# Attention B: smaller square blocks on GpSimd, and roots and arctangents of ScalarE joined over two pairs of tiles

## The edit

`beside_clips`, the width of GpSimd's early blocks, becomes 23 x 128 = 2944 columns instead of 3072. With eight of them the early part ends at column 23552 instead of 24576, and the two later blocks are 4096 and 3072 columns instead of 4096 and 2048. `squares_of` is computed from this list: for pairs 0 to 7 it gave blocks 2, 3, 4, 6, 7, 8, 9, 10 before, and gives 2, 3, 5, 6, 7, 9, 10, 10 now. In heads 1 to 15 ScalarE takes the roots of pairs (0,1), (2,3), (4,5) in one instruction each of 8192 columns, and pairs 6 and 7 singly; a joined instruction waits for what its last pair needs. In all heads the arctangents are taken in four instructions of 8192 columns instead of eight of 4096.

```diff
--- before.py
+++ after.py
@@ -1640,11 +1640,12 @@
             run_of = {i: r for r, tiles in enumerate(runs) for i in tiles}
             run_after = {p: [r for r, tiles in enumerate(runs) if tiles[0] // 2 == p] for p in range(PAIRS)}
             n_runs, n_bank_parts = len(runs), len(bank_parts)
-            beside_clips, pair_cols = 3 * T // 2, 2 * T
+            beside_clips, pair_cols = 23 * P, 2 * T
             early = [(k * beside_clips, (k + 1) * beside_clips) for k in range(PAIRS)]
             by_pool = (NT - 1) * T
             squares = early + [(c, min(c + pair_cols, by_pool)) for c in range(PAIRS * beside_clips, by_pool, pair_cols)]
             squares_of = [next(k + 1 for k, (_, c1) in enumerate(squares) if c1 >= min((p + 1) * pair_cols, by_pool)) for p in range(PAIRS)]
+            root_groups = [(0, 1), (2, 3), (4, 5), (6,), (7,)]
             with ExitStack() as ctx:
                 def sem(name):
                     return ctx.enter_context(nc.semaphore("ab_" + name))
@@ -1895,19 +1896,25 @@
 
                     @block.scalar
                     def _(act):
-                        def root_pair(head, p):
-                            pair = flat(2 * p, 2 * p + 1)
-                            rest = pair if head == 0 else f[:, NT - 1, :] if p == PAIRS - 1 else None
+                        def root_pairs(head, pairs):
+                            tiles = flat(2 * pairs[0], 2 * pairs[-1] + 1)
+                            rest = tiles if head == 0 else f[:, NT - 1, :] if pairs[-1] == PAIRS - 1 else None
                             if rest is not None:
 
-                                act.wait_ge(neg_ready, head * NT + 2 * p + 2)
+                                act.wait_ge(neg_ready, head * NT + 2 * pairs[-1] + 2)
                                 nc.scalar.activation(rest, rest, ACT.Square).then_inc(self_squared, 1)
 
-                                act.wait_ge(self_squared, p + 1 if head == 0 else PAIRS + head)
+                                act.wait_ge(self_squared, pairs[-1] + 1 if head == 0 else PAIRS + head)
                             if head > 0:
 
-                                act.wait_ge(squared, (head - 1) * len(squares) + squares_of[p])
-                            nc.scalar.activation(pair, pair, ACT.Abs_reciprocal_sqrt, bias=1.0, scale=-1.0).then_inc(rooted, 1)
+                                act.wait_ge(squared, (head - 1) * len(squares) + squares_of[pairs[-1]])
+                            nc.scalar.activation(tiles, tiles, ACT.Abs_reciprocal_sqrt, bias=1.0, scale=-1.0).then_inc(rooted, len(pairs))
+
+                        def arctangents(head, pairs):
+
+                            act.wait_ge(c_taken, number(head, "numerators", (pairs[-1] + 1) * per_pair))
+                            tiles = flat(2 * pairs[0], 2 * pairs[-1] + 1)
+                            nc.scalar.activation(tiles, tiles, ACT.Arctan).then_inc(arctaned, len(pairs))
 
                         def log_run(head, run):
                             tiles = flat(runs[run][0], runs[run][-1])
@@ -1934,12 +1941,10 @@
                                                  accum_out=ncol[:, i:i + 1]).then_inc(f_ready, 1)
 
                         for h in range(H):
-                            for p in range(PAIRS):
-                                root_pair(h, p)
-                            for p in range(PAIRS):
-
-                                act.wait_ge(c_taken, number(h, "numerators", (p + 1) * per_pair))
-                                nc.scalar.activation(flat(2 * p, 2 * p + 1), flat(2 * p, 2 * p + 1), ACT.Arctan).then_inc(arctaned, 1)
+                            for pairs in [(p,) for p in range(PAIRS)] if h == 0 else root_groups:
+                                root_pairs(h, pairs)
+                            for p in range(0, PAIRS, 2):
+                                arctangents(h, (p, p + 1))
                             nc.scalar.preload_act_table_set("natural_log_exp_and_others")
                             for run in run_after[0]:
                                 log_run(h, run)
```

## What the kernel has to compute

```python
cos = jnp.einsum('bhsd,bhtd->bhst', q, k)
g_dist = jnp.arccos(jnp.clip(cos, -1.0 + EPS, 1.0 - EPS))
attn_score = (1.0 + g_dist) ** (-3.2)
n_r = jnp.sum(attn_score, axis=-1)
n_c = jnp.sum(attn_score, axis=-2)
k_tilde = n_r[..., :, None] ** -1 * attn_score * n_c[..., None, :] ** -1
probs = k_tilde / jnp.maximum(jnp.sum(k_tilde, axis=-1, keepdims=True), 1e-12)
out = jnp.einsum('bhst,bhtd->bhsd', probs, v)
```

## The kernel as it stood

| what | value |
|---|---|
| time, median of 3 runs | 2924.91 us (2924.74 to 2937.46) |
| span of the profiled execution, slowest core (core 7) | 2941.2 us |
| span of core 0 in the same execution, granted clock | 2899.5 us, 0.859 |
| VectorE busy, slowest core | 2569.6 us, 87% |
| ScalarE busy, slowest core | 2371.8 us, 81% |
| TensorE busy, slowest core | 2212.1 us, 75% |
| GpSimd busy, slowest core | 940.2 us, 32% |
| core 0, 2000 to 2500 us (attention B, about four heads) | VectorE 488.0, ScalarE 490.2, TensorE 347.7, GpSimd 212.0 us busy |

### Profiler output for the unedited kernel

One profiled execution on the slowest core, in us unless ns is written; L12 is line 12 of the kernel. 1 busy time (PEld: TensorE's weight loads), 2 busy tenths in 40 slices (PEclk: granted clock), 3 DMA queues, 4 the chain that ended last, 5 costly groups with the idle time before them and its releaser, 6 DMA issues. The chain is left out here.

```text
span 2941.2 us, 29503 instructions; the slowest of 8 cores (2895.1 to 2941.2 us)
## 1 busy us (share of the span) xinstructions
PE 2212.1 (75%) x10276; PEld 776.8 (26%) x10276; DVE 2569.6 (87%) x3526; ACT 2371.8 (81%) x2074; POOL 940.2 (32%) x560
## 2 busy tenths in 40 slices
PE   6899998799957878667786686766667676676846
PEld 3222222445412222222222122222222222222213
DVE  5888887456679999999999999999999999999943
ACT  1576776411268999999999999999999999999991
POOL 1122223100110715336253352624427254261500
PEclk8798999788757878778778778888888888788887
DMA  2000000100110000000000000000000000000001
GB/s 85 21 17 16 15 15 10 46 1 22 43 43 11 1 11 1 11 11 0 11 1 11 11 1 11 1 11 11 1 11 1 11 5 7 11 1 0 1 1 42
DMA packets 28592, 39.68 MB, mean 13 GB/s; under 512 B 5965, under 2 KB 23501, under 8 KB 28445
## 3 DMA queue, kind: packets, MB, share of 16 engines
q1 hardware_dynamic: 28301, 37.69, 4.7%
q10 hardware_dynamic: 144, 0.10, 0.0%
HBM read 27.62 MB, written 9.96 MB: 13 GB/s over the span
## 5 line engine op out<-in xcount | busy, mean ns | idle before, releaser
L1894 POOL TENSOR_TENSOR ab_f<-ab_f 128x3072 f32<-128x3072 f32 (+2 forms) x150 | 794.7, 5307 | 1147.4 <-DVE ab_neg L1813 1147.4
L1807 DVE TENSOR_SCALAR ab_f<-ab_psC 128x1024 f32<-128x1024 f32 (+1 forms) x614 | 598.6, 1033 | 36.3 <-PE ab_psC L1725 20.6
L1823 DVE TENSOR_TENSOR ab_f<-ab_psC,ab_f 128x1024 f32<-128x1024 f32 (+1 forms) x615 | 590.7, 1033 | 4.7 <-PE ab_psC L1729 3.0
L1754 PE MATMUL ab_psX<-ab_f,ab_per_right 128*128 128x512 f32 x640 | 371.3, 664 | 292.0 <-ACT ab_f L1924 291.8
L1725 PE MATMUL ab_psC<-ab_qs,ab_ks 97*128 97x512 bf16 (+1 forms) x1024 | 413.3, 443 | 145.1 <-DVE ab_f L1807 101.9
L1725 PE MATMUL ab_psC<-X 97*128 97x512 bf16 (+1 forms) x1024 | 404.6, 434 | 121.1 <-DVE ab_f L1807 93.5
L1933 ACT ACTIVATE ab_f<-ab_f 128x2048 f32<-128x2048 f32 x256 | 491.1, 1919 | 1.0
L1910 ACT ACTIVATE ab_f<-ab_f 128x4096 f32<-128x4096 f32 x128 | 454.8, 3608 | 22.6 <-POOL ab_f L1894 21.7
L1942 ACT ACTIVATE ab_f<-ab_f 128x4096 f32<-128x4096 f32 x128 | 450.8, 3603 | 1.0 <-DVE ab_f L1823 0.8
L1729 PE MATMUL ab_psC<-ab_neg,ab_two 128*128 128x512 fp8e4 x1024 | 424.7, 415 | 0.0
L646 ACT ACTIVATE aa_pt<-aa_ps 128x512 f32<-128x512 f32 (+3 forms) x640 | 301.7, 541 | 126.4 <-PE aa_ps L673 123.9
(11 more groups left out here) (222 smaller groups left out, 2074.8 us busy)
## 6 DMA issues: line engine op xcount, KB each, us to landing
f_ew<-in_expert_w SPq DMA_DIRECT2D x4, 1024.0 KB
parts_b_q<-pb_part SPq DMA_DIRECT2D x24, 128.0 KB
parts_b_k<-pb_part SPq DMA_DIRECT2D x24, 128.0 KB
aa_q<-parts_a_q SPq DMA_DIRECT2D x31, 96.0 KB
aa_k<-parts_a_k SPq DMA_DIRECT2D x31, 96.0 KB
X<-in_x SPq DMA_DIRECT2D x4, 512.0 KB, 6.8
parts_a_q<-pa_part SPq DMA_DIRECT2D x24, 64.0 KB, 1.9
parts_a_k<-pa_part SPq DMA_DIRECT2D x24, 64.0 KB, 1.9
```

What stands on the lines that cost most here:

```text
L1754: nc.tensor.matmul(psX[k % 2][:], per_right[:], f[:, i, c:c + BANK], start=True, stop=False)
L1807: last = nc.vector.tensor_scalar(place_of(n)[:, a:b, :], cosine, CLIP, -CLIP, ALU.min, ALU.max)
L1823: last = nc.vector.tensor_tensor(place_of(n)[:, a:b, :], numerator, place_of(n)[:, a:b, :], ALU.mult)
L1894: nc.gpsimd.tensor_tensor(cols, cols, cols, ALU.mult).then_inc(squared, 1)
```

## Forecast, written ahead of the run

ScalarE and VectorE, both busy 98% of a head of about 124.5 us, wait for each other in turn. 15 x (6.3 - 1.1) = 78 us, 2925 + 78 = 3003 us, range 2983 to 3018.

## Timing with the edit

The edit cost 2.3% of the run time.

| | before | after |
|---|---|---|
| time, median of 4 runs each | 2931.18 us (2924.74 to 2945.25) | 3007.31 us (2987.42 to 3028.82) |
| span of core 2, profiled execution | 2895.1 us | 2969.8 us |
| span of the slowest core, profiled execution | 2941.2 us | 2988.0 us |
| VectorE, ScalarE busy, slowest core | 2569.6, 2371.8 us | 2550.1, 2359.3 us |
| a head of attention B, mean over 13 heads, core 0 | 124.80 us | 129.72 us |

The ratio after to before is 1.0226, with a 95% interval of 1.0130 to 1.0321: slower, though the interval leaves open whether by more than 2%. Executions disturbed on one half of the chip are left out of this ratio but not of the medians. (The time of before is one run more than the 2924.91 us told above.)

What follows compares the result with a forecast made beforehand.

Steps and rivals of the forecast that it cites:

- Pair 5 now needs block 9: ScalarE's roots in attention B: block 9 is ready at 1607.5, two more pairs stand behind it, roots end 6.7 us later.
- Four joined arctangents give back 0.1 us each: ScalarE's arctangents: joining gives back 0.1 us at each of four, so the logarithms start 6.3 us later.
- The delay passes on undiminished: VectorE already waits 1.08 us at pair 1, so the delay reaches clips, last signs and next squares, once per head.
- The rival: The clips catch up the delay; only 15 x 1.5 us relief stays, about 2903 us; faster by over 0.5%: chance 0.04.
- The signs overlap less: VectorE's signs beside GpSimd's blocks: shorter blocks overlap less, about 0.15 us at each of 7 pairs, 1.1 us a head.
- 15 x 5.2 = 78 us: The sum over 15 heads, 15 x (6.3 - 1.1) = 78 us, added to 2925 us for 3003 us.
- the signs' term: VectorE's signs: 1.1 us a head given back by less overlap with GpSimd's blocks.
- the roots' term: ScalarE's roots: their end comes 6.95 - 0.25 = 6.7 us later a head.
- its base of 2925 us: The whole kernel's time before the change, to which the forecast added 78 us.

## Looking back

### Why the prediction was right, and where its terms were off

The main cause of the measured outcome is a boundary. With blocks of 2944 columns the eight early blocks of GpSimd end at column 23552, short of pair 5's end at 24576, and the next block ends at 27648, short of pair 6's end at 28672. So the root of pair 5, and of pair 4 where they are joined, waits for the ninth block, which GpSimd can finish only 12.2 us after the last signs. ScalarE stands idle 7.66 us there, where before it waited 1.47 us (ahead of pair 6), and its roots end 28.17 us after the last signs instead of 21.40. That the boundary is the cause was shown by adding one cut at pair 5's end and leaving all else of the change in place: the head fell from 129.72 to 124.59 us, against 124.80 us before, and the kernel's ratio to the one before from 1.0226 to 0.9972 (0.9920 to 1.0023, no difference).

Point by point:

- *Pair 5 now needs block 9, ready about 12.2 us after the last signs, and pairs 4 and 5 fall behind it, so the roots end 6.7 us later.* Right: the joined root of pairs 4 and 5 started at 12.16 us and the roots ended 6.77 us later.
- *Four joined arctangents give back 0.1 us each.* Right: eight single ones took 28.16 us, four joined 27.79; with the arctangents single again the head took 0.37 us more.
- *The delay passes on undiminished, as VectorE was already waiting for ScalarE at pair 1.* Right: VectorE's waits for ScalarE's powers went from 10.2 to 41.8 us between 1300 and 2500 us on one core, and in the changed kernel and four others (the width alone, the joining alone, one more cut, single arctangents) the time of a head moved by the sum of three terms read from the traces, the end of the roots, the arctangents and the signs, to within 0.03 us. The rival, that slack in the clips takes the delay up, falls with it.
- *The signs overlap less and give back 0.15 us at each of 7 pairs, 1.1 us a head.* The mechanism was right, the size too small: a sign instruction fell from 2.66 to 2.45 us, and the seven steps gave back 1.50 us. The prediction had credited about two thirds of the 0.22 us by which a block shrank; 0.21 of it came back.
- *15 x 5.2 = 78 us, for 3003 us.* The heads measured 15 x 4.92 = 74 us, and the medians 2931.18 and 3007.31 us stand 76 us apart. The difference of the 4 us is mostly the signs' term, 15 x 0.4 = 6 us, less 1 to 2 us by which the roots' term was too small (6.77 for 6.7 us a head) and by rounding. That 3003 came as near as 4 us to the measured 3007.31 is in part luck: the sum was 4 us too high, its base of 2925 us was 6 us under the 2931.18 us measured with the change, and the four times of the changed kernel spread over 41 us.

One step was missed without harm to the forecast: it named only pair 5 as moved behind a later block. Pair 6 moved too, from block 9 to block 10. In the changed kernel this is hidden, as the root of pairs 4 and 5 ends at 12.16 + 6.95 = 19.1 us and block 10 is done at 17.33. With the width changed alone it was not hidden: pair 6 waited another 1.65 us, and the head took 3.55 us more where 1.9 to 2.4 had been expected. Of the 4.92 us a head, then, 3.55 come from the width alone, and 1.37 from joining on top of it, though the joining alone, at the old width, made a head 0.35 us shorter.

The Trainium skill, "SBUF — State Buffer", section "Who interferes with whom", says that a VectorE instruction of the tensor_scalar kind in a mode that uses both of its ports and a GpSimd instruction exclude each other, and the second to start is fully blocked. The traces agree with this for the signs: before, a block ran to 1555.53 us and the signs that had started at 1555.01 took 0.37 us more than alone; after, a block ran to 1715.85 and signs that had started at 1715.55 took 0.16 us more. An overlap of 0.52 cost 0.37, one of 0.30 cost 0.16: all but 0.15 us of each. That the signs run in such a mode is not shown itself; that they took 2.29 us for 4096 columns, and a clip 1.21 us for 1024, fits it. By the same page a VectorE instruction with at most one input in SBUF outside such a mode does not contend. The clips of 1024 columns out of PSUM agree: before, on core 0, they took 1.220 us in the mean with no GpSimd block running (1657 to 1665 us) and 1.209 us beside one (1675 to 1679.5 us).

### What to carry to other kernels

When one engine's work is cut into blocks and another engine's into tiles, the wait of each tile is set by the block that crosses its end: before a width is changed, list for every tile the block that it needs, in the old and the new cut, and look for those whose number moved across the last release. Read the wait again after joining instructions, since a joined one waits for its last part and takes the earlier parts with it: joining was free where its block was early and cost 1.37 us a head where it was late. Where whole times spread by a per cent, the pitch of a repeated stage in the trace is the sharper measure: it tells 0.37 us in 130 apart.

### What the hardware showed that was not expected

- The time of a head hardly depended on the granted clock of TensorE. In the kernel before, heads on core 6 took 124.79 to 124.81 us at granted clocks of 0.76 to 0.80 and, later in the same execution, 124.78 to 124.80 us at 0.83 to 0.87. Only single heads were longer: one at 0.80 on the same core took 124.97 us, two at 0.75 and 0.72 on core 4 took 124.91 and 124.90 us, and in the changed kernel with single arctangents two on core 4, at 0.78 and 0.73, took 131.03 us against 130.07 us of its others. The stage waits for VectorE and ScalarE. Core 7, the slowest of the kernel before, lost its time ahead of this stage: it started its first block behind the last signs of the same head 41 us after core 0 (1137.5 against 1096.2 us) and ended 42 us after it.
- Two ScalarE instructions one behind the other overlap: one of 4096 columns is shown with 3.60 us and one of 8192 with 7.02 us, 0.18 us less than two, but joining two saved only (28.16 - 27.79)/4 = 0.09 us of the engine's time. The Trainium skill, "ScalarE: Activation LUTs", section "What ACT_TABLE_LOAD costs", says that such instructions back to back overlap by about 93 ns. The runs agree: eight arctangents of 3.603 us each took 28.16 us in a row, 0.09 us less at each of the seven places where two meet.
- GpSimd's square with both inputs the same took about 0.19 us and 1.67 ns a column (5.093, 5.308 and 7.013 us for 2944, 3072 and 4096 columns), and blocks followed one another without a gap: 2944, 4096 and 3072 columns took 17.33 us in a row, against 5.09 + 7.01 + 5.31 = 17.41 us singly.
